# Three tiles ahead instead of two in a mixture-of-experts feed-forward

### Which function is being tuned?

```python
def ffn(x, wr, br, W1, b1, W2, b2):          # x: 8 x 256 x 128, W1: 8 x 128 x 512, W2: 8 x 512 x 128
    expert_idx = mod(floor(x @ wr + br), 8)
    out = zeros_like(x)
    for e in range(8):
        h = relu(x @ W1[e] + b1[e])
        y = h @ W2[e] + b2[e]
        out = where(expert_idx == e, y, out)
    return out

x = x + 0.5 * ffn(layernorm(x), ...)
x = x + attention(layernorm(x), ...)         # elu(q)+1, elu(k)+1, gated, 16 heads
x = x + 0.5 * ffn(layernorm(x), ...)
```

### What does the change do?

AHEAD goes from 2 to 3 in all three programs that use it (TensorE, ScalarE, VectorE), and `hh` and `hl` get four buffers each instead of three. `h32`, `xt` and the PSUM buffers stay as they were. The wait of `hidden_high` for the buffer follows the new count.

```diff
-AHEAD = 2
+AHEAD = 3
+SPLIT = 4
...
-        hh, hl = sb("hh", [P, 3, FC, P], FP16), sb("hl", [P, 3, FC, P], FP16)
+        hh, hl = sb("hh", [P, SPLIT, FC, P], FP16), sb("hl", [P, SPLIT, FC, P], FP16)
...
-                        MM(out, hh[:, t % 3, c, :], hi, start=(c == 0), stop=False)
-                        MM(out, hh[:, t % 3, c, :], lo, start=False, stop=False)
-                        ins = MM(out, hl[:, t % 3, c, :], hi, start=False, stop=(c == FC - 1))
+                        MM(out, hh[:, t % SPLIT, c, :], hi, start=(c == 0), stop=False)
+                        MM(out, hh[:, t % SPLIT, c, :], lo, start=False, stop=False)
+                        ins = MM(out, hl[:, t % SPLIT, c, :], hi, start=False, stop=(c == FC - 1))
...
-                    k = t % 3
                     dve.wait_ge(s["relu_done"], t + 1)
-                    if t >= 3:
-                        dve.wait_ge(s["y_done"], t - 2)
-                    V.tensor_copy(hh[:, k], h32[:, k]).then_inc(s["hh_done"], 1)
+                    if t >= SPLIT:
+                        dve.wait_ge(s["y_done"], t - SPLIT + 1)
+                    V.tensor_copy(hh[:, t % SPLIT], h32[:, t % 3]).then_inc(s["hh_done"], 1)
...
-                    k = t % 3
                     dve.wait_ge(s["hh_done"], t + 1)
-                    V.tensor_tensor(hl[:, k], h32[:, k], hh[:, k], ALU.subtract).then_inc(s["hl_done"], 1)
+                    V.tensor_tensor(hl[:, t % SPLIT], h32[:, t % 3], hh[:, t % SPLIT], ALU.subtract).then_inc(s["hl_done"], 1)
```

### What does the profiler show before the change?

How to read it: one execution, slowest core, us unless ns; L and a number is a source line. 1 busy time by engine, 2 the same in 40 slices (tenths; PEclk the granted TensorE clock), 3 DMA queues, 4 the chain that set the end, 5 groups by cost and what they waited for, 6 DMA issues and landing times.

```text
span 241.8 us, 4676 instructions
## 1 busy us (share of the span) xinstructions
PE 117.7 (49%) x1426; PEld 98.3 (41%) x1426; DVE 158.6 (66%) x566; ACT 128.7 (53%) x362; POOL 122.9 (51%) x147
## 2 busy tenths in 40 slices
PE   0000001079877977157686856200009966788610
PEld 0000000068876867113465744100009865677510
DVE  1985356999756866159699999985004965666830
ACT  2006992979865676007997948070007675665600
POOL 6210676502655534624997785477720344555560
PEclk9999999999999979557999995555555999999985
DMA  5999972157889781079700000023739998881000
GB/s 136 227 152 359 298 206 69 45 101 258 311 288 317 273 302 66 4 215 286 180 1 3 0 0 3 3 88 120 291 119 280 302 332 287 289 325 52 13 23 0
DMA packets 31049, 40.04 MB, mean 166 GB/s; under 512 B 3576, under 2 KB 24736, under 8 KB 31024
## 3 DMA queue, kind: packets, MB, share of 16 engines
q1 hardware_dynamic: 28272, 34.42, 47.8%
q0 software_dynamic: 2752, 5.32, 6.5%
HBM read 12.04 MB, written 10.84 MB: 95 GB/s over the span
## 4 chain that ended last, share of the span: by engine, by line
DVE 27%; PE 23%; issue 14%; ACT 12%; DMA 8%; POOL 6%; SPq 4%; another core or an unknown queue 1%; POOLq 1%; ACTq 0%; DVEq 0%
PE bank L582 5%; ACT h L504 4%; DMA stage<-in_L_ffn_W 4%; DVE blocks L975 4%; POOL sorted L375 3%; ACT norm L449 3%; PE bank L580 3%; PE bank L633 3%; PE bank L581 3%; PE bank L635 3%; DVE stats L758 2%; PE bank L634 2%; SPq L248 2%; PE bank L606 2%; DVE ybuf L1037 2%
## 5 line engine op out<-in xcount | busy, mean ns | idle before, releaser
L1018 DVE CAST hh<-h 128x512 f16<-128x512 f32 x46 | 20.1, 438 | 41.7 <-ACT h L504 36.7
L375 POOL DMA_INDIRECT sorted<-rows,pos x32 | 31.7, 990 | 22.5 <-DVE rows L813 14.0
L384 POOL DMA_INDIRECT out<-ybuf,xin x23 | 24.5, 1063 | 33.6 <-DVE ybuf L1043 27.9
L384 POOL DMA_INDIRECT y<-ybuf,xin x23 | 23.9, 1040 | 31.2 <-DVE ybuf L1037 24.1
L449 ACT ACTIVATE norm<-rows,shift,rstd 128x128 f32<-128x128 f32 x48 | 20.8, 481 | 22.3 <-DVE shift L799 22.2
L1028 DVE TENSOR_TENSOR hl<-h,hh 128x512 f16<-128x512 f32 x46 | 31.8, 692 | 0.9
L495 ACT ACTIVATE xt<-bank 128x256 f16<-128x256 f16 x46 | 18.5, 401 | 25.8 <-PE bank L606 22.2
L606 PE MATMUL bank<-ident,xin 128*128 128x128 f16 x92 | 13.8, 235 | 30.9 <-DMA xin<-sorted 30.2
L504 ACT ACTIVATE h<-bank,stage 128x128 f32<-128x128 f32 x72 | 20.8, 401 | 9.4 <-PE bank L582 8.9
L504 ACT ACTIVATE h<-bank,blocks 128x128 f32<-128x128 f32 x64 | 18.3, 375 | 4.5 <-PE bank L582 3.7
L606 PEld LDWEIGHTS bank<-ident,xin 128*128 128x128 f16 x92 | 7.5, 105 | 32.3 <-DMA xin<-sorted 31.3
(11 more groups left out here) (209 smaller groups left out, 513.2 us busy)
## 6 DMA issues: line engine op xcount, KB each, us to landing
stage<-blocks SPq DMA_DIRECT2D x18, 578.0 KB
spare<-blocks SPq DMA_DIRECT2D x12, 578.0 KB
stage<-in_L_ffn_W SPq DMA_DIRECT2D x8, 512.0 KB, 11.4
sorted<-empty_row SPq DMA_DIRECT2D x1, 2990.0 KB, 15.1
xin<-sorted SPq DMA_DIRECT2D x23, 130.0 KB, 3.1
sorted<-empty_row SPq DMA_DIRECT2D x1, 1518.0 KB, 14.7
xin<-sorted SPq DMA_DIRECT2D x23, 66.0 KB, 2.9
rows<-in_L_attn_x SPq DMA_DIRECT2D x4, 256.0 KB, 3.9
```

What stands on the lines that cost most here:

```text
L375: G.indirect_dma_start(sorted_d[f], bass.IndirectOffsetOnAxis(ap=pos[:, j:j + 1].bitcast(U32), axis=0), rows[:, j, 0:WIDTH[f]], None).then ...
L384: G.indirect_dma_start((y_d, out_d.rearrange("b s d -> (b s) d"))[f], bass.IndirectOffsetOnAxis(ap=xin[:, t % XIN, ID:ID + 1].bitcast(U32) ...
L1018: V.tensor_copy(hh[:, k], h32[:, k]).then_inc(s["hh_done"], 1)
```

### How fast was the old version?

| what | before |
|---|---|
| time, median of 3 runs (range) | 234.12 us (233.93 to 234.35) |
| span of the profiled execution | 241.8 us |
| TensorE busy | 117.7 us, 49% |
| VectorE busy | 158.6 us, 66% |
| ScalarE busy | 128.7 us, 53% |
| GpSimd busy | 122.9 us, 51% |

### Did it help?

Change in run time: +2.0%.

| | before | after |
|---|---|---|
| time, median (range) | 234.24 us (233.93 to 234.78, 4 runs) | 239.19 us (238.75 to 239.60, 4 runs) |
| ratio | | 1.0204, 95% interval 1.0166 to 1.0242 |
| span of the profiled execution | 241.8 us | 236.9 us |
| busy: TensorE, VectorE | 117.7, 158.6 us | 114.8, 159.9 us |
| busy: ScalarE, GpSimd | 128.7, 122.9 us | 130.5, 121.6 us |

The kernel became slower by 4.95 us. The profiled execution of before was an unusually long one, its span 7.6 us over the timed median, while a span is otherwise about 2 us under the time; so the two traces can't be subtracted, and from here on the trace of a run with before's order of work (the first experiment: 234.11 us in its profiled execution, span 232.4 us) stands for before.

What follows compares the result with a forecast made beforehand. No engine was taken as full; a 6.28 us loop per three tiles, held by y's two PSUM buffers, would stay. The ends save at most 1.3 us, about half expected, 0.6 us: 233.5 us, between 231.8 and 235.4.

Steps and rivals of the forecast that it cites:

- A loop of 6.28 us for three tiles: Second feed-forward: second matmuls wait for y write-outs two tiles back; 6.28 us per three tiles stays, nothing gained mid-loop.
- The write-out stands behind one more split, and that is neutral: VectorE's program: y's write-out follows split t+1 instead of t; TensorE's order shifts likewise, so the loop keeps its 6.28 us.
- The two ends save up to 0.66 us each: End of each feed-forward: 1.95 us between last splits less a 1.29 us store; at most 1.3 us in both.
- The strongest way to the other side: Loop ends: last split no earlier, one more write-out and store each, 2 x 1.29 us, about 236.7 us; slower: 0.28.
- The opening costs little: Loop start: three splits before the first write-out cost little, as first second matmuls await their own split anyway; no size given.

Runs made afterwards that it cites:

- the first experiment: Against the kernel after, AHEAD set back from 3 to 2, the four buffers each for hh and hl kept; 235.06 us, ratio 1.0019 to before.

### Why was the prediction wrong?

**The main cause.** Running further ahead puts one more write-out and one more store behind the last split (VectorE's making of `hh` and `hl` for the last tile) of each feed-forward, and the last split doesn't come earlier to pay for it. With only the last three tiles three ahead the kernel took 239.41 us against 234.59 us of before (1.0200), the whole loss; with only these three put back to two it took 234.96 us (1.0017), none of it. VectorE executes its program in order, and y's write-out for tile t stands behind the split of tile t+3 there instead of t+2. When the last split is late, four tiles wait behind it for their write-out instead of three, and GpSimd starts their stores 1.29 us apart: the last store starts 6.18 and 6.57 us after the last split instead of 4.76 and 5.29 us. That is 2.70 us of the 4.95 us. The Trainium skill (Perfetto Trace Analysis, Tensor Engine Instruction (MATMUL, LD_WEIGHTS)) calls the queues of VectorE, ScalarE and GpSimd strict first-in-first-out; the trace agrees, as the first write-out behind the last split of the second feed-forward started only 1.14 us after it, when the instructions of that split were ending.

**Point by point.**

- *A loop of 6.28 us for three tiles, with VectorE idle for 2.00 us in it, stays as it is, and nothing comes from the middle.* The conclusion held: three ahead for the first 20 tiles, with the last three at two, changed nothing (1.0017). That was luck in part, as its ground was weak. The bursts of three splits and the 2.00 us of idle came from a profiled execution with a span of 241.8 us, 7.6 us over the timed median; in a trace of usual length with two tiles ahead (span 232.4 us) they are missing, and no such loop was there to stay.
- *The write-out stands behind one more split, and that is neutral.* The order was read rightly, but it isn't neutral at the end of the loop. With TensorE three ahead and VectorE kept at two, the time was 235.69 us (1.0029, 0.9990 to 1.0068), so TensorE's new order alone doesn't bring the loss.
- *The two ends save up to 0.66 us each.* This is the step that failed. It let the last split come earlier by up to the 1.95 us between the last two splits, and subtracted a store of 1.29 us. The last split came no earlier: counted from the first split of its feed-forward it came at 41.14 us instead of 40.89 us in the first and at 38.43 us instead of 37.47 us in the second. The store was paid in full: the end grew by 1.42 us and by 1.28 us. In the second feed-forward the first matmuls of the last tile start 0.13 us after its weight copy lands, with two ahead and with three, and a longer lead of the engines didn't bring that copy earlier. But the copy isn't needed for the loss: with the 15 weight copies of each feed-forward left out, three ahead still took 4.07 us more than two, and the last split came 1.21 us later in the first feed-forward and only 0.51 us earlier in the second.
- *The strongest way to the other side: no earlier last split, one more write-out and store in each feed-forward, 2 x 1.29 us, 236.7 us.* This was the mechanism. The two ends grew by 2.70 us together, close to its 2.58 us, but the kernel lost 4.95 us.
- *The opening costs little.* Three ahead for the first 20 tiles, with the late first write-out that goes with it, cost nothing that could be measured (1.0017). With the weight copies left out, the first write-out of the second feed-forward came 1.34 us later with three ahead, and the last store 0.78 us later; what part of that is the opening's wasn't separated.

**What stays open.** About 2.2 us of the 4.95 us are not in the two ends. The times place this remainder in the last three tiles too, as these alone bring it and take it back; what carries it was not separated. Between the traces of two and of three ahead, the last store starts 4.53 us later: 2.70 us in the two ends, 1.21 us by last splits that come later after the first split of their loop (0.25 and 0.96 us), and 0.62 us ahead of the first loop and between the loops. The last part is within the scatter of single executions: with the last three tiles put back to two, that trace is 1.21 us later in these same places. Of the 0.96 us, 0.49 us is the last copy of the second feed-forward, which took longer to land. TensorE's granted clock may have a share in the last splits that come later: in the first feed-forward of after, matmuls 0.11 us apart stand on the chain up to 91.4 us, where they are 0.06 us apart with two ahead. Of the four executions of after, the two with a mean clock of 0.866 and 0.867 took 239.6 us, the two with 0.879 and 0.885 took 238.8 us; but even the latter are 4.5 us over before, and the runs of before show no such relation (234.4 us at 0.869, 236.3 us at 0.880). The clock doesn't lengthen the end of the second feed-forward: it is 6.57 us both after, with a clock of 0.64 in 220 to 224 us, and with the last three tiles alone at three, with 1.00 there.

### What carries over to other kernels?

A lead is paid at the end of every loop: each place that the front half runs ahead leaves one more tile's back half behind the last front half, and if the back half ends in something serial (here a store every 1.29 us) that is the price, per loop. Ask first whether the last front half will really come earlier. When a transfer with its own pace releases it, a longer lead can't bring it earlier, and here it hardly came earlier without the transfers either. The lead can be cut for the last tiles alone, which here gave back before's time (1.0017) and no more. And before reading a pattern off a trace, compare the span of the profiled execution with the timed runs.

### What did the hardware show that was not expected?

When TensorE stood still for rows, the granted clock went to its lower level of 1.2 GHz just as the last tiles' work came. Windows of after in the first feed-forward (stretch, length, then busy us and instructions of TensorE, its weight loads, VectorE, ScalarE, GpSimd, then granted clock, DMA share and GB/s):

```profile
86.00:88.00 2.00, 0.06 (x1) 0.07 (x2) 1.38 (x3) 0.06 (x1) 1.05 (x1) 1.00 0.46 165
88.00:90.00 2.00, 2.00 (x21) 2.00 (x22) 0.00 (x0) 0.78 (x3) 0.98 (x1) 0.51 0.82 273
90.00:92.00 2.00, 2.00 (x26) 2.00 (x25) 1.19 (x3) 1.13 (x4) 0.00 (x0) 0.64 0.73 298
```

The same stretches with two tiles ahead:

```profile
86.00:88.00 2.00, 0.66 (x12) 0.67 (x13) 0.96 (x3) 0.34 (x1) 1.09 (x2) 1.00 0.76 286
88.00:90.00 2.00, 1.85 (x34) 1.68 (x32) 0.46 (x2) 1.53 (x6) 0.75 (x1) 1.00 0.68 234
```

After, TensorE was busy for 0.06 us of one stretch, and the next 2 us were granted 0.51 of the clock, with matmuls 0.11 us apart on the chain instead of 0.06 us; with two ahead some work fell into the wait and the clock stayed at 1.00. The Trainium skill (TensorE: Matmul & The Clock Gate, HAM oscillation — how this bites in real kernels) describes such a fall of the clock in a wait for DMA between bursts of matmuls; these rows agree with it. With the last three tiles alone at three, TensorE was busy for 0.02 us of 86 to 88 us, and the low clock came later, in 90 to 92 us (0.50). The clock isn't the main cause of the loss, as executions of after with a mean clock like before's (0.879 and 0.885) still took 238.8 us.
